# Routed experts on gathered 128-token tiles in place of all tokens, in a two-layer vision tower

## The diff under test

Routing now ends in lists. From each token's two best experts the kernel counts, with small products on TensorE, a place for each pair of token and choice in a DRAM table of rows sorted by expert, and how many tiles of 128 rows each expert fills. The tokens are turned to rows (tokens on the partitions), and GpSimd scatters them into that table, twice (two choices, six groups of 96 tokens), each row with the number of its destination at its end. TILES is 16. For each tile SyncE reads the tile's place in the table into a register and loads its 128 rows; TensorE turns them, ScalarE and VectorE split them, TensorE reads the expert's number into a register and makes gate and up products with weights addressed by it (all eight experts' split weights stay in SBUF), turns the hidden rows, and makes the down product; ScalarE copies it to SBUF and GpSimd scatters its rows to a second DRAM table by the numbers in the tile's own rows. There are four slots for tile rows (ROW_SLOTS); slot t % 4 is loaded again once the scatter of tile t has ended. After the last scatter, both choices' rows are loaded for all tokens, weighted, summed and stored. The shared expert's first down product stands ahead of the tiles and its second at their end. Weight loads of before the mixture, and some semaphores of earlier stages, are also rearranged.

The core of the diff:

```diff
+TILE = 128
+TILES = (TOP * TOK + EXP * (TILE - 1)) // TILE
+PER_EXPERT = -(-TOK // TILE)
+XROWS = (EXP * PER_EXPERT + TILES - EXP) * TILE
+ROW = EMB + 1
...
+SLOT_OF = (4, 3, 0, 1, 2, 5, 6, 7)
+LOADS = [("shared", 0, 5), ("shared", 1, 6), ("expert", 0, 4), ("expert", 1, 3), ("expert", 2, 0), ("expert", 3, 1),
+         ("expert", 6, 6), ("expert", 7, 7), ("expert", 4, 2), ("expert", 5, 5)]
...
+            def load_rows(t):
+                if t >= ROW_SLOTS:
+                    sp.wait_ge(y_out[t % ROW_SLOTS], 16 * (t // ROW_SLOTS))
+                b = sp.value_load(table[1:2, t:t + 1], min_val=0, max_val=XROWS // TILE - 1)
+                sp.dma_start(xrow[:, t % ROW_SLOTS, :], xd[bass.ds(b * TILE, TILE), :])\
+                  .then_inc(row_in[t % ROW_SLOTS], 16)
+            for t in range(HALVES):
+                sp.wait_ge(x_out[t], 16 * TOP * RC)
+            sp.wait_ge(S["routed"], DONE["table", 1])
+            for t in range(TILES):
+                load_rows(t)
+            for b in range(ROW_SLOTS):
+                sp.wait_ge(y_out[b], 16 * (TILES // ROW_SLOTS))
+            for c in range(RC):
+                rows = slice(2 * RT * c, 2 * RT * c + 2 * RT)
+                for k in range(TOP):
+                    sp.dma_start(chosen[:, 2 * c:2 * c + 2, k, :],
+                                 yd[k * TOK + rows.start:k * TOK + rows.stop, :].rearrange("(g p) f -> p g f", p=RT))\
+                      .then_inc(y_in[c], 16)
+            for c in range(RC):
+                sp.wait_ge(S["mixed"], c + 1)
+                sp.dma_start(out[2 * RT * c:2 * RT * c + 2 * RT, :].rearrange("(g p) f -> p g f", p=RT),
+                             acc[:, 2 * c:2 * c + 2, :]).then_inc(S["stored"], 16)
+            sp.wait_ge(S["stored"], 16 * RC)
...
+            def dispatch(t, n):
+                k, c = n // RC, n % RC
+                if n == 0:
+                    pool.wait_ge(S["prefilled"], 32)
+                    pool.wait_ge(S["ids_ready"], HALVES)
+                    pool.wait_ge(S["row_act"], t + 1)
+                    pool.wait_ge(S["routed"], DONE["places", t])
+                if n == RC:
+                    pool.wait_ge(S["row_dve"], t + 1)
+                pool.indirect_dma_start(xd, bass.IndirectOffsetOnAxis(place[:, t, k, c:c + 1], 0), tok_rows[t][:, k, c, :],
+                                        None).then_inc(x_out[t], 16)
+            for t in range(HALVES):
+                for n in range(TOP * RC):
+                    dispatch(t, n)
+            for t in range(TILES):
+                pool.wait_ge(S["t_y"], t + 1)
+                pool.indirect_dma_start(yd, bass.IndirectOffsetOnAxis(xrow[:, t % ROW_SLOTS, EMB:EMB + 1].bitcast(U32), 0),
+                                        yrow[:, t % 2, :], None).then_inc(y_out[t % ROW_SLOTS], 16)
...
+            def x_high(t):
+                act.wait_ge(S["x_t"], t + 1)
+                if t >= 2:
+                    act.wait_ge(S["gu_mm"], gate_up(UPS + t - 2, 1))
+                act.activation(xT_hi[:, t % 2, :, :], ps[:, 5, 0:EMB].rearrange("p (c n) -> p c n", c=CH), ACT.Copy)\
+                   .then_inc(S["xt_hi"], 1)
+            def tile_silu(t):
+                act.wait_ge(S["gu_mm"], gate_up(UPS + t, 0))
+                if t >= 2:
+                    act.wait_ge(S["h_mul"], UPS + t - 1)
+                act.activation(sil_t[:, t % 2, :], ps[:, 2 * (t % 2), 0:MOE_I], ACT.Silu).then_inc(S["silu"], 1)
+            def h_high(t):
+                act.wait_ge(S["t_t"], t + 1)
+                if t >= 2:
+                    act.wait_ge(S["down_mm"], SHARED_DOWNS + t - 1)
+                act.activation(hT_hi[:, t % 2, :, :], ps[:, 4, 0:MC * TILE].rearrange("p (c n) -> p c n", c=MC), ACT.Copy)\
+                   .then_inc(S["h_hi"], 1)
+            def weigh(t):
+                act.wait_ge(S["down_mm"], SHARED_DOWNS + t + 1)
+                if t >= 2:
+                    act.wait_ge(y_out[(t - 2) % ROW_SLOTS], 16 * ((t - 2) // ROW_SLOTS + 1))
+                act.activation(yrow[:, t % 2, :], ps[:, 6 + t % 2, 0:EMB], ACT.Copy).then_inc(S["t_y"], 1)
+            x_high(0)
+            split_after = {1: 4, 3: 5, 4: 6, 5: 7}
+            for t in range(TILES + 2):
+                if t + 1 < TILES:
+                    x_high(t + 1)
+                if t < TILES:
+                    tile_silu(t)
+                if 1 <= t <= TILES:
+                    h_high(t - 1)
+                if t >= 2:
+                    weigh(t - 2)
...
+            def add_shared(e, g):
+                dve.wait_ge(S["down_mm"] if e == 0 else S["last_mm"], g + 1)
+                dve.scalar_tensor_tensor(out=acc[:, g, :], in0=shared_out(e, g), scalar=swt[:, g:g + 1],
+                                         in1=acc[:, g, :], op0=ALU.mult, op1=ALU.add).then_inc(S["acc_done"], 1)
...
+            def x_low(t):
+                dve.wait_ge(S["xt_hi"], t + 1)
+                if t >= 2:
+                    dve.wait_ge(S["gu_mm"], gate_up(UPS + t - 2, 1))
+                dve.tensor_tensor(xT_lo[:, t % 2, :, :], ps[:, 5, 0:EMB].rearrange("p (c n) -> p c n", c=CH),
+                                  xT_hi[:, t % 2, :, :].bitcast(F32), ALU.subtract).then_inc(S["xt_lo"], 1)
+            def tile_product(t):
+                dve.wait_ge(S["silu"], UPS + t + 1)
+                dve.wait_ge(S["gu_mm"], gate_up(UPS + t, 1))
+                if t >= 2:
+                    dve.wait_ge(S["t_t"], t - 1)
+                dve.tensor_tensor(hp[:, t % 2, :], sil_t[:, t % 2, :], ps[:, 1 + 2 * (t % 2), 0:MOE_I], ALU.mult)\
+                   .then_inc(S["h_mul"], 1)
+            def h_low(t):
+                dve.wait_ge(S["h_hi"], UPS + t + 1)
+                if t >= 2:
+                    dve.wait_ge(S["down_mm"], SHARED_DOWNS + t - 1)
+                dve.tensor_tensor(hT_lo[:, t % 2, :, :], ps[:, 4, 0:MC * TILE].rearrange("p (c n) -> p c n", c=MC),
+                                  hT_hi[:, t % 2, :, :].bitcast(F32), ALU.subtract).then_inc(S["t_lo"], 1)
+            split_weights(LOAD_OF[2])
+            x_low(0)
+            split_after = {0: 3, 2: 4, 4: 5, 5: 6, 6: 7}
+            for t in range(TILES + 1):
+                if t + 1 < TILES:
+                    x_low(t + 1)
+                if t < TILES:
+                    tile_product(t)
+                if t >= 1:
+                    h_low(t - 1)
+                if t in split_after:
+                    split_weights(LOAD_OF[split_after[t]])
+                if t in (8, 9):
+                    shared_low(1, t - 8)
+            dve.wait_ge(S["acc_done"], GROUPS)
+            for g in range(GROUPS):
+                add_shared(1, g)
+            dve.wait_ge(S["acc_done"], 2 * GROUPS)
+            for c in range(RC):
+                dve.wait_ge(y_in[c], 32)
+                for k in range(TOP):
+                    for g in (2 * c, 2 * c + 1):
+                        last = dve.scalar_tensor_tensor(out=acc[:, g, :], in0=chosen[:, g, k, :], scalar=wts[:, k, g:g + 1],
+                                                        in1=acc[:, g, :], op0=ALU.mult, op1=ALU.add)
+                    if k < TOP - 1:
+                        link(last)
+                last.then_inc(S["mixed"], 1)
...
+            def turn(src, t, b):
+                for c in range(RC):
+                    for k in range(CH):
+                        o = EMB * c + 128 * k
+                        last = pe.transpose(ps[0:RT, b + o // 512, o % 512:o % 512 + 128], src[:, k, group(RC * t + c)],
+                                            ident)
+                return last
...
+            def ranks(t):
+                pe.wait_ge(S["routed"], DONE["mask", t])
+                if t == 0:
+                    pe.wait_ge(S["tri_ready"], 1)
+                for c in range(RC):
+                    o = 320 + 32 * t + EXP * c
+                    g = RC * t + c
+                    for i in range(g + 1):
+                        last = pe.matmul(ps[0:RT, 4, o:o + EXP], tri[:, 0:RT] if i == g else tri[:, RT:],
+                                         msum[:, i // RC, i % RC, :], start=(i == 0), stop=(i == g))
+                last.then_inc(S["route_mm"], 1)
...
+                lower, upper, _ = weight_part(e, 1)
+                for m, (_, r) in enumerate(MCH):
+                    o = EMB * m
+                    last = exact(shared_out(e, g), hid[e][0][0:r, m, group(g)], hid[e][1][0:r, m, group(g)],
+                                 upper[0:r, o:o + EMB], lower[0:r, o:o + EMB], m == 0, m == MC - 1)
+                last.then_inc(S["last_mm"] if e else S["down_mm"], 1)
...
+                    ranks(1)
+                    counts()
+                if n == 8:
+                    turn_residual(1)
+                if n == 9:
+                    tiles_so_far()
+                if n == 10:
+                    tile_table()
+            for g in range(GROUPS):
+                shared_down(0, g)
+            def turn_rows_in(t):
```

(271 more changed lines are left out.)

558 lines of the change are left out of this document (287 added, 271 removed).

## The program it belongs to

```python
logits = x_flat @ gate_w.T                       # 576 tokens, 8 experts
scores = jax.nn.softmax(logits, axis=-1)
_, topk_ids = jax.lax.top_k(scores, 2)
in_topk = jax.nn.one_hot(topk_ids, E, dtype=x.dtype).sum(axis=1)
w = scores * in_topk
gu = jnp.einsum('nh,eih->nei', x_flat, experts_gate_up)      # I = 352
g, u = (gu[..., :I], gu[..., I:])
h = jax.nn.silu(g) * u
expert_out = jnp.einsum('nei,ehi->neh', h, experts_down)
out = jnp.einsum('neh,ne->nh', expert_out, w)
shared = jax.nn.silu(x_flat @ shared_gate_w.T) * (x_flat @ shared_up_w.T) @ shared_down_w.T
shared_weight = jax.nn.sigmoid(x_flat @ shared_expert_gate_w.T)
out = out + shared_weight * shared
```

## The kernel as it stood

| | |
|---|---|
| time before, median of 3 runs | 387.67 us (387.35 to 394.14) |
| the profiled execution's own time | 391.69 us |
| its span, first to last instruction | 389.8 us |
| TensorE busy with products | 344.4 us, 88% |
| VectorE, ScalarE, GpSimd busy | 59%, 46%, 33% |
| mean granted TensorE clock | 0.964 |
| HBM read, written | 29.67 MB, 0.61 MB |

### Profiler output for the unedited kernel

The page is one execution under the profiler, slowest core; times in us unless marked ns, Lnnn a source line. Parts: engine busy times, 40 slices in busy tenths (PEclk is TensorE's granted clock), DMA queues, the critical chain, the costliest instruction groups (busy, mean ns, idle before and its releaser), DMA issues.

```text
span 389.8 us, 7034 instructions
## 1 busy us (share of the span) xinstructions
PE 344.4 (88%) x2670; PEld 281.0 (72%) x2670; DVE 231.0 (59%) x484; ACT 179.5 (46%) x353; POOL 129.2 (33%) x129
## 2 busy tenths in 40 slices
PE   5979797588999887749799997799899999999996
PEld 4869465234446555536499985799799999999996
DVE  1669696654633489988569624625835645546541
ACT  3367354449556350432354736733443633634530
POOL 5496374500000306935000013322432523523540
PEclk9999899689999999879899999999999999999999
DMA  8994008200002400021200000046203113020001
GB/s 260 434 435 187 1 4 270 83 0 2 1 2 75 150 0 1 1 95 36 95 0 2 1 3 0 2 159 228 92 22 111 43 71 113 8 105 3 0 2 61
DMA packets 9395, 30.72 MB, mean 79 GB/s; under 512 B 1386, under 2 KB 3282, under 8 KB 8851
## 3 DMA queue, kind: packets, MB, share of 16 engines
q1 hardware_dynamic: 9058, 30.07, 20.9%
q0 software_dynamic: 304, 0.22, 0.2%
HBM read 29.67 MB, written 0.61 MB: 78 GB/s over the span
## 4 chain that ended last, share of the span: by engine, by line
PE 61%; DVE 16%; ACT 9%; issue 8%; POOL 2%; DMA 1%; DVEq 1%; ACTq 0%; SPq 0%; POOLq 0%
PE ps L1334 12%; PE ps L1336 11%; PE ps L1335 11%; PE ps L1314 4%; PE ps L1328 3%; PE ps L1528 3%; PE ps L1499 3%; DVE hlo L1264 2%; DVE kx L875 2%; PE ps L1320 2%; PE ps L1418 2%; PE ps L1407 2%; DVE prod L1293 1%; DVE sc L1076 1%; ACT rstd L534 1%
## 5 line engine op out<-in xcount | busy, mean ns | idle before, releaser
L1334 PE MATMUL ps<-xhi,guhi 128*128 128x288 f32 (+1 forms) x240 | 72.2, 301 | 3.9 <-DVE prod L1293 3.7
L1335 PE MATMUL ps<-xhi,gulo 128*128 128x288 f32 (+1 forms) x240 | 70.7, 295 | 0.0
L1336 PE MATMUL ps<-xlo,guhi 128*128 128x288 f32 (+1 forms) x240 | 70.6, 294 | 0.0
L515 POOL TENSOR_TENSOR sil<-sil,gate 128x288 f32<-128x288 f32 (+1 forms) x48 | 45.0, 939 | 69.6 <-ACT sil L777 67.7
L1293 DVE TENSOR_TENSOR prod<-sil,ps 128x288 f32<-128x288 f32 (+1 forms) x60 | 26.9, 450 | 65.0 <-POOL sil L515 51.6
L777 ACT ACTIVATE sil<-ps 128x288 f32<-128x288 f32 (+1 forms) x60 | 24.5, 408 | 65.5 <-PE ps L1336 65.4
L1334 PEld LDWEIGHTS ps<-xhi,guhi 128*128 128x128 f32 (+1 forms) x240 | 42.9, 179 | 7.3 <-DVE prod L1293 5.2
L1335 PEld LDWEIGHTS ps<-xhi,gulo 128*128 128x128 f32 (+1 forms) x240 | 42.9, 179 | 0.1
L1336 PEld LDWEIGHTS ps<-xlo,guhi 128*128 128x128 f32 (+1 forms) x240 | 42.9, 179 | 0.0
L1334 PE MATMUL ps<-hhi,dnhi 128*128 128x288 f32 (+1 forms) x120 | 36.1, 301 | 1.9 <-DVE hlo L1264 1.9
L1335 PE MATMUL ps<-hhi,dnlo 128*128 128x288 f32 (+1 forms) x120 | 35.4, 295 | 0.0
(11 more groups left out here) (234 smaller groups left out, 779.2 us busy)
## 6 DMA issues: line engine op xcount, KB each, us to landing
guraw<-moe_gu SPq DMA_DIRECT2D x10, 704.0 KB, 4.0
w1a<-w1x SPq DMA_DIRECT2D x1, 4096.0 KB, 16.0
w2a<-w2x SPq DMA_DIRECT2D x1, 4096.0 KB, 25.6
gate<-gate_dram SPq DMA_DIRECT2D x9, 288.0 KB, 6.8
dnraw<-moe_down SPq DMA_DIRECT2D x10, 256.0 KB, 4.2
fw<-ffn_w SPq DMA_DIRECT2D x2, 1024.0 KB, 10.3
X<-patches SPq DMA_DIRECT2D x6, 288.0 KB, 5.1
dnraw<-moe_down SPq DMA_DIRECT2D x10, 96.0 KB, 4.7
```

The source lines that it names most:

```text
L515: pool.tensor_tensor(sil[0:rows, 1, n % 2, :], sil[0:rows, 0, n % 2, :], gate[0:rows, e - SHARED, half(t)], ALU.mult).then_inc(S["gated"], 1)
L1334: pe.matmul(bank, whi, xh, start=first, stop=False)
L1335: pe.matmul(bank, wlo, xh, start=False, stop=False)
L1336: return pe.matmul(bank, whi, xl, start=False, stop=final)
```

## Forecast, written ahead of the run

The row slots were to bound the kernel, TensorE waiting for scatter and load each round: start 266 us, free rounds 15, twelve rounds 132, last rounds 8, end 12, sum 433; with the clock 435 us, range 402 to 464.

## Measured

Slower: a run takes 18.5% more time than it did.

| | before | after |
|---|---|---|
| median of the runs | 389.03 us (4 runs) | 461.3 us (4 runs, 460.28 to 462.71) |
| ratio to before | | 1.1849, 95% interval 1.1786 to 1.1912 |
| span of the profiled execution | 389.8 us | 460.9 us |
| TensorE busy | 344.4 us, 88% | 322.1 us, 70% |
| mean granted TensorE clock | 0.964 | 0.850 |

The account below looks back on a forecast made before the run.

Parts of the forecast that it names:

- The saving of products: Routed experts on TensorE: sixteen tiles of 4 us, 64 us, in place of about 114 us, a saving of 50.
- the two transposes of a tile's rows: Part of a tile's work on TensorE: five transposes at about 0.2 us each, adding 1.0 us a tile.
- The round: From the fifth tile on, TensorE's work plus its wait for the slot: 11 us, twelve times, 132 us.
- 4 us of work: TensorE's products and transposes for one tile: 1.9, 1.1 and 1.0 us.
- 7 us of trip: TensorE's wait each round from the fifth tile: copy, scatter, load, semaphores and register load, estimated at 7 us.
- a few us for the clock: TensorE mostly idle, so its granted clock may fall and lengthen the 4 us; the forecast went from 433 to 435.
- 3 to 4.5 us on the scatter: In the trip, GpSimd's scatter of a tile's rows would take perhaps 3 to 4.5 us.
- The 2.1 us for the load: In the trip, SyncE's load of the next tile's rows into the freed slot would take 2.1 us.
- Start and end: Tiles start near 266 us; last rounds and second shared down product 8 us; last scatter, loads, sums and store 12 us.
- three free rounds: Rounds ahead of those that wait for a slot, with weight splits: 15 us.
- The other side: Trip short enough to be hidden, rounds near 4 to 5 us, end near 355 us; faster by over 2% given 0.09.

## Afterwards

### Why the prediction was right, and which terms were too small

**The main cause.** The time is lost because a slot of tile rows is loaded again only when the scatter of the tile that held it has ended, and with four slots that puts copy, scatter, register load and load between the end of one down product and the next thing TensorE may do. The changed kernel took 461.3 us, 72 more than before. With the destination numbers copied out, so that the same four slots come free once the rows are turned, it took 367.65 us, and with eight slots 367.52: removing that wait alone takes 94 us away, the clock's share in it, and turns the change into a gain over the kernel before of about 22 us by the ratios of 0.942 and 0.944. With five slots it took 385.6 us.

**The saving of products was real.** The prediction said that a tile needs 4 us of TensorE, so sixteen 64 us, against about 14 us for each expert over all tokens, or 114. With eight slots, so without the wait, a tile's round is 3.5 us in the later rounds, at a granted clock of 1.00; the two transposes of a tile's rows took 0.22 us there, half of what I had put. But fifteen rounds from the first turn to the last took 58.0 us, 3.9 each, because some of the early ones wait, most of it for VectorE: sixteen are about 62 us.

**The round was right in its sum, wrong in its parts.** The forecast was 4 us of work and 7 us of trip, so 11 us a round, with a few us for the clock over the whole. In a round read from the changed kernel's chain of waits it was 6.3 and 5.9 us; the mean round is 12.0. Over twelve rounds that is, by estimate from that one, some 28 us too little for the work and 13 us too much for the trip: that the sum came so close is partly luck. Even so the 461.3 us lie 26 us above the forecast of 435, and less than 3 us below the top of its range. The trip is 0.4 us of copy with 0.3 behind it, 2.4 for the scatter, 0.7 for SyncE and its register, 2.1 for the load. I had put 3 to 4.5 us on the scatter, from plain GpSimd transfers issued at 2.6 to 5.1 us of the kernel, and the transfer engines were full from 5 us on; in the rounds they are busy 7% of the time. The 2.1 us for the load came from a store, and held. The Trainium skill, page "DMA: Bandwidth & Descriptors", section "Anatomy of one DMA — SWDGE (gpsimd) path", gives about 2.0 us plus bytes over 436 GB/s for a transfer on GpSimd's path, so for 128 KB an estimate of 2.3 us; the trace agrees, with 2.4 us for the scatter in seven of the eleven rounds and up to 3.2 in the others.

**The clock was underrated.** The prediction allowed "a few us". After each idle stretch TensorE works most of the round at half of its clock: products of 352 columns are 0.29 us apart against 0.16 in the kernel with eight slots. With filler products in the wait, which keep the granted clock at 1.00 and leave the trip at about 6 us, the kernel took 439.2 us (one run): 22 us are the clock's. When the wait goes, they go with it: with eight slots the granted clock is 1.00 in the later rounds.

**Start and end were too early.** The tiles were to start at 266 us and start at 278; from the start to the turn of the last tile's rows I had 147 us and it took 153.5 (three free rounds of 11.0 us instead of 15, twelve with the trip of 142.5 instead of 132); behind that 20 us and it took 29.4. These three sums are 28 us above the 433 that stood before the allowance for the clock. The start is explained: GpSimd's weight splits now run beside the feed-forward ahead of the mixture, and some of VectorE's copies there take 1.8 us in place of 0.3. With those splits held back the tiles start at 267.1 us. At the end TensorE's work on the last tiles, with the second shared down product between, and then the last tile's own trip count. From the timeline, ScalarE's copy of the last tile and GpSimd's scatter:

```profile
445.95 0.39 ACT L983 ACTIVATE yrow<-ps 128x256 f32<-128x256 f32 x1 [1.74 <-PE ps L1612]
446.61 0.96 POOL L654 DMA_INDIRECT yd<-yrow,xrow  x1 [1.16 <-ACT yrow L983]
```

and from the chain of waits what follows:

```profile
446.61 2.39 DMA yd<-yrow,xrow
...
450.45 4.35 DMA chosen<-yd
454.83 0.89 DVE acc L1580 x2
```

That copy starts 14.5 us after the last turn, where I had 8 us, and 15.0 us before the end, where I had 12: a scatter, six loads of both choices' rows (the one on the chain takes 4.35 us), sums and stores. The kernel before had 3.4 us behind its last product. No run here tried a shorter end.

**The other side.** The strongest way to a gain was that the trip be hidden, at about 355 us. Copying one column of numbers out of each tile's rows brought it near that, to 367.65 us. The traces say where the rest of the saving went. In the kernel before, the routed products run from 260.1 to 386.35 us, 126 us; with the column copied, the tiles take 71 us from the first turn to the last copy, 55 less. But they start at 278.7 us, 18.6 later, and the end behind them is 14.8 us long instead of 3.4; that leaves 25 us between the two profiled spans (389.8 and 364.7).

### What to carry to other kernels

Before sizing engines, follow a buffer from its load to the wait that frees it, and ask which step of the loop comes next on the bound engine: here the turn of tile t+4 follows right behind the down product of tile t, so that with n slots the trip (copy, scatter, register load, load) and one tile's work have n-3 rounds to fit into; with one (four slots) the trip was paid in full each time, with two (five slots) every second time, and with five (eight slots) not at all. If a transfer reads only a small part of a buffer, copy that part out and release the rest. When busy time goes down and the span goes up, look for the window in which no engine works, and test whether slower products beside it are a cause or a consequence.

### What the runs showed of the hardware

VectorE's operations stretched to the length of GpSimd's. While GpSimd subtracted weight parts in operations of 1.75 to 1.91 us, VectorE's copies of 288 columns took up to 1.82 us instead of 0.31. GpSimd lost little: the same subtractions took 1.70 us in the run that moved them behind the feed-forward. The timeline of the changed kernel, VectorE and then GpSimd (start us, us, operation):

```profile
205.99 0.46 DVE L1360 TENSOR_TENSOR hid_lo<-hg,hid_hi 128x288 fp32r<-128x288 f32 x1
206.37 1.82 DVE L1358 CAST hid_hi<-hg 128x288 fp32r<-128x288 f32 x1
208.22 1.81 DVE L1360 TENSOR_TENSOR hid_lo<-hg,hid_hi 128x288 fp32r<-128x288 f32 x1
209.95 4.00 DVE L1315 SCALAR_TENSOR_TENSOR h<-xs,vec,h 128x288 f32<-128x288 f32 x2
...
206.01 5.73 POOL L621 TENSOR_TENSOR wslot<-wraw,wslot 128x704 fp32r<-128x704 f32 x3 [23.59 <-ACT wslot L834]
211.97 3.51 POOL L621 TENSOR_TENSOR wslot<-wraw,wslot 128x704 fp32r<-128x704 f32 x2 [0.23 <-ACT wslot L834]
```

VectorE's operations are long while GpSimd runs, and about 0.31 and 0.46 us before and after. The Trainium skill, page "SBUF — State Buffer", section "SBUF: two separate sides", says that some VectorE operations and GpSimd share a pair of ports that one of them holds for a whole instruction; the trace agrees, with 1.82 us against 0.31 for the same copy.

A transfer of 128 KB kept its price while the transfer engines were busy only 7% of the time: in eleven rounds a scatter of 128 rows took 2.4 to 3.2 us from issue to landing, and a load of 128 rows 2.0 to 2.1.
